# A four-layer graph network on one core: statistics and projection of the first layer done per edge, not per node

## What was changed

The e0 stage now also forms mean (with a running count's reciprocal, read from a new table as one broadcast row for each group), deviation and the projection, on each edge's running values instead of each node's final ones. The projected rows, 128 numbers wide, are stored, and n1 gathers them. The node's own part joins through a wider node weight (128x512 per tile in place of two smaller products). A new row stands for nodes without an edge. Counts and logarithms by edge are made once in the placement stage before e0.

```diff
-        e0_tab = dram("e0_tab", (NPAD + 1, 4 * D))
+        e0_tab = dram("e0_tab", (NPAD + 1, D))
+        inv_tab = dram("inv_tab", (GROUPS, ROWS))
...
+                    pe.matmul(ps[0][:, 0:3 * D], w_at[:, :], w_three[:, :, :].rearrange("p j n -> p (j n)"), start=True,
+                              stop=True).then_inc(mul, 1)
...
+                    v.wait_ge(kept_in, 16)
+                    v.tensor_tensor_scan(run_len[:, :], kept8[:, :], units[:, :], 0.0, ALU.mult, ALU.add)
+                    link(v.tensor_tensor_scan(unbroken[:, :], kept8[:, :], units[:, :], 1.0, ALU.mult, ALU.mult))
...
+                    link(v.scalar_tensor_tensor(out=edge_cnt[:, :], in0=unbroken[:, :], scalar=carry[:, 0:1],
+                                                in1=run_len[:, :], op0=ALU.mult, op1=ALU.add))
+                    v.sem_inc(carried, 1)
+                    v.reciprocal(edge_inv[:, :], edge_cnt[:, :]).then_inc(inv_made, 1)
...
-                    unrolled(gather)
+                    def add_bias(g, u, r):
+                        drained(pool, res_out, u, r)
+                        pool.sem_inc(sent, 1)
+                        ready(pool, mixed, g, TPG)
+                        pool.sem_inc(sent, 1)
+                        pool.tensor_tensor(res[:, u], mixed_rows[:, u], row_bc(c_post[:, :]), ALU.add).then_inc(res_there, 1)
+
+                    unrolled(gather, (3, add_bias))
...
-                    def turn_back(g, u, r):
-                        for q in range(4):
-                            pe.wait_ge(scanned[q], g + 2)
-                            passed(pe, taken[q], g)
-                            for k in range(TPG):
-                                ins = pe.transpose(pr[q][:, k * P:(k + 1) * P], run[q][:, u, k * P:(k + 1) * P],
-                                                   ident[:, :])
-                            ins.then_inc(back[q], 1)
-
-                    pipeline(pe, (1, messages), (0, turn_ea), (2, turn_back))
+                    def project(g, u, r):
+                        ready(pe, means, g)
+                        pe.wait_ge(scanned[3], g + 2)
+                        pe.wait_ge(scanned[2], g + 2)
+                        ready(pe, std_there, g)
+                        for k in range(TPG):
+                            if not (isinstance(g, int) and g == 0):
+                                pe.wait_ge(mixed, g * TPG + (k + 1 - TPG))
+                            for q, tile in enumerate((mean, run[3], run[2], std)):
+                                ins = pe.matmul(py[k][:, :], tile[:, u, k * P:(k + 1) * P],
+                                                w_agg[:, q, :, :].rearrange("p j n -> p (j n)"), start=(q == 0), stop=(q == 3))
+                            ins.then_inc(prod, 1)
+
+                    pipeline(pe, (1, messages), (0, turn_ea), (3, project))
...
+                        freed(v, mean_sqs, g)
+                        freed(v, prod, g, TPG)
...
-                    pipeline(v, (1, scans))
+                    def averages(g, u, r):
+                        landed(v, inv_in, u, r)
+                        v.wait_ge(scanned[0], g + 2)
+                        freed(v, squares, g)
+                        v.tensor_tensor(mean[:, u, :], run[0][:, u, :], inv[:, u, :], ALU.mult).then_inc(means, 1)
+                        v.wait_ge(scanned[1], g + 2)
+                        passed(v, var_there, g)
+                        v.tensor_tensor(mean_sq[:, :], run[1][:, u, :], inv[:, u, :], ALU.mult).then_inc(mean_sqs, 1)
+
+                    def variance(g, u, r):
+                        ready(v, mean_sqs, g)
+                        ready(v, squares, g)
+                        passed(v, floored, g)
+                        v.tensor_tensor(var[:, :], mean_sq[:, :], square[:, :], ALU.subtract).then_inc(var_there, 1)
+
+                    def mix(g, u, r):
+                        freed(v, res_there, g)
+                        for k in range(TPG):
+                            v.wait_ge(parted, g * TPG + (k + 1))
+                            v.scalar_tensor_tensor(out=mixed_rows[:, u, k, :], in0=py[k][:, 2 * D:3 * D],
+                                                   scalar=column(edge_alog, g, k), in1=part[:, u, k, :],
+                                                   op0=ALU.mult, op1=ALU.add).then_inc(added, 1)
+                        for k in range(TPG):
+                            v.wait_ge(added, g * TPG + (k + 1))
+                            v.tensor_tensor(mixed_rows[:, u, k, :], mixed_rows[:, u, k, :], py[k][:, 0:D], ALU.add)\
+                                .then_inc(mixed, 1)
+
+                    pipeline(v, (0, scans), (0, averages), (0, variance), (1, mix))
...
-                    def take_back(g, u, r):
-                        for q in range(4):
-                            ready(act, back[q], g)
-                            if q == 0:
-                                drained(act, res_out, u, r)
-                            act.copy(res[:, u, :, q, :], pr[q][:, :].rearrange("p (k d) -> p k d", k=TPG))\
-                                .then_inc(taken[q], 1)
+                    def deviation(g, u, r):
+                        ready(act, means, g)
+                        passed(act, var_there, g)
+                        act.activation(square[:, :], mean[:, u, :], ACT.Square).then_inc(squares, 1)
+                        ready(act, var_there, g)
+                        passed(act, std_there, g)
+                        act.activation(dev[:, :], var[:, :], ACT.Relu).then_inc(floored, 1)
+                        ready(act, floored, g)
+                        freed(act, prod, g, TPG)
+                        act.activation(std[:, u, :], dev[:, :], ACT.Sqrt, bias=eps[:, :]).then_inc(std_there, 1)
+
+                    def parts(g, u, r):
+                        freed(act, mixed, g, TPG)
+                        for k in range(TPG):
+                            act.wait_ge(prod, g * TPG + (k + 1))
+                            act.activation(part[:, u, k, :], py[k][:, D:2 * D], ACT.Copy, scale=column(edge_log, g, k))\
+                                .then_inc(parted, 1)
 
                     def store(g, u, r):
-                        ready(act, taken[3], g)
-                        act.dma_start(edge_rows_of(e0_tab, g), res[:, u, :, :, :].rearrange("p k q d -> p k (q d)"))\
-                            .then_inc(res_out[u], 16)
-
-                    pipeline(act, (1, gates), (0, take_ea), (3, store), (2, take_back))
-
-        def scalars(g, which):
-
-            s = nsc[:, g, which, :] if isinstance(g, int) else nsc[:, bass.ds(g, 1), which, :].rearrange("p o k -> p (o k)")
-            return bc(s, D)
+                        ready(act, res_there, g)
+                        act.dma_start(edge_rows_of(e0_tab, g), res[:, u, :, :]).then_inc(res_out[u], 16)
+
+                    pipeline(act, (1, gates), (0, take_ea), (1, deviation), (2, parts), (4, store))
...
+                    unrolled(gather_steps(pool, e0_tab, agg, last_i, got, sent, lambda p, g: freed(p, summed, g)))
...
-                        passed(pe, h0t_there, g)
-                        turn(pe, pt, h0[:, u], turned)
-
-                    def times_a(g, u, r):
+                        freed(pe, h0t_there, g)
+                        turn(pe, pt[u], h0[:, u], turned)
+
+                    def project(g, u, r):
                         ready(pe, h0t_there, g)
-                        passed(pe, a_biased, g)
+                        passed(pe, x1_there, g)
                         for k in range(TPG):
-                            ins = pe.matmul(pa[:, k * D:(k + 1) * D], h0t[:, u, k * P:(k + 1) * P], w_a[:, :],
-                                            start=True, stop=True)
-                        ins.then_inc(a_prod, 1)
-
-                    def turn_agg(g, u, r):
-                        for q in range(4):
-                            if q == 0:
-                                ready(pe, shifted, g)
-                            if q == 3:
-                                ready(pe, std_there, g)
-
-                            if q < 2:
-                                if not (isinstance(g, int) and g == 0):
-                                    pe.wait_ge(q_taken, g * 4 - 1 + q)
-                            else:
-                                pe.wait_ge(q_taken, g * 4 + q - 1)
-                            turn(pe, pq[q % 2], agg[:, u, :, q * D:(q + 1) * D], q_turned)
-
-                    def project(g, u, r):
-                        ready(pe, q_taken, g, 4)
-                        for k in range(TPG):
-                            if k == 0:
-                                passed(pe, x1_there, g)
-                            for q in range(4):
-                                pe.matmul(py[k][:, :], aggt[:, q, k * P:(k + 1) * P],
-                                          w_agg[:, q, :, :].rearrange("p j n -> p (j n)"), start=(q == 0), stop=False,
```

(158 more changed lines are left out.)

140 lines of the change are left out of this document (86 added, 54 removed).

## What the kernel has to compute

```python
h = relu(layernorm(x))
ea = edge_attr @ W_ee + b_ee
m = concatenate([h[dst], h[src], ea]) @ W_pre + b_pre          # one row per edge
cnt = segment_sum(1, dst); deg = max(cnt, 1)
mean = segment_sum(m, dst) / deg
mean_sq = segment_sum(m * m, dst) / deg
std = sqrt(relu(mean_sq - mean * mean) + 1e-5)
mx, mn = segment_max(m, dst), segment_min(m, dst)              # 0 without an edge
agg = concatenate([mean, mx, mn, std])
avg_log = mean(log(cnt + 1)); s_log = log(deg + 1)
scaled = concatenate([agg, agg * (s_log / avg_log), agg * (avg_log / s_log)])
x = x + (concatenate([h, scaled]) @ W_post + b_post) @ W_lin + b_lin
```

## Where the time went without the edit

| what | value |
|---|---|
| device time, median of 3 | 7280.06 us (7270.86 to 7281.01) |
| the profiled execution | 7284.73 us, span 7283.0 us |
| mean granted TensorE clock | 0.837 |
| projection of the four aggregates on TensorE (n1) | 1076.6 us busy |
| turning gathered rows and adding the edge part on TensorE (e0) | 141.2 + 223.7 us busy |
| turning the scans back on TensorE (e0) | 248.9 us busy |
| the two gates and the square on ScalarE (e0) | 63.8 + 62.6 + 58.5 us busy |
| the four scans on VectorE (e0) | 125.1 + 123.5 + 123.0 + 122.9 us busy |
| copy of the turned h0 out of PSUM on ScalarE (n1) | 58.1 us busy |
| gather of last-edge rows on GpSimd (n1) | 396.8 us busy, 392 instructions |

### Profiler output for the unedited kernel

One profiled execution on the slowest core, in us unless ns is written; L12 is line 12 of the kernel. 1 busy time (PEld: TensorE's weight loads), 2 busy tenths in 40 slices (PEclk: granted clock), 3 DMA queues, 4 the chain that ended last, 5 costly groups with the idle time before them and its releaser, 6 DMA issues. The chain is left out here.

```text
span 7283.0 us, 111461 instructions
## 1 busy us (share of the span) xinstructions
PE 5200.7 (71%) x26060; PEld 3869.0 (53%) x26060; DVE 4755.8 (65%) x13555; ACT 2623.2 (36%) x5500; POOL 3863.6 (53%) x3845
## 2 busy tenths in 40 slices
PE   3654888899999998886667667777466367466466
PEld 2443666566666665554445444444456356356455
DVE  5985777566666665333899978887279336246269
ACT  3552556333333333443222255555122123123122
POOL 0003666333333332776555467676775577676776
PEclk8886878899999999998888888888577568578578
DMA  4544666443434443343444466665478369479379
GB/s 161 173 159 85 198 198 204 148 138 128 137 130 136 132 134 106 121 122 108 129 148 148 152 198 204 204 205 180 132 222 243 102 180 282 125 197 286 109 203 262
DMA packets 1206407, 1206.93 MB, mean 166 GB/s; under 512 B 227819, under 2 KB 910595, under 8 KB 1205984
## 3 DMA queue, kind: packets, MB, share of 16 engines
q1 hardware_dynamic: 846624, 493.13, 24.2%
q0 software_dynamic: 144512, 337.01, 17.3%
q10 hardware_dynamic: 215040, 374.17, 13.7%
HBM read 647.14 MB, written 559.12 MB: 166 GB/s over the span
## 5 line engine op out<-in xcount | busy, mean ns | idle before, releaser
L1901 PE MATMUL p_acc<-p_ring,p_hot 128*128 x6272 | 1278.2, 375 | 873.2 <-ACT p_hot L1887 794.3
L1901 PEld LDWEIGHTS p_acc<-p_ring,p_hot 128*128 128x128 f32 x6272 | 1150.8, 263 | 1001.3 <-issue 991.0
L1871 POOL DMA_INDIRECT p_ring<-z_tab,r_src_i x1176 | 1124.9, 957 | 518.1 <-issue 336.9
L1887 ACT CAST p_hot<-m_s 128x512 f32<-128x512 uint8 x784 | 481.3, 618 | 1676.4 <-POOLq L1877 1459.9
L1213 PE MATMUL n_py<-r_w_agg,n_aggt 128*128 128x384 f32 x3136 | 1076.6, 487 | 1.1 <-DVE n_x L1268 1.1
L1213 PEld LDWEIGHTS n_py<-r_w_agg,n_aggt 128*128 128x128 f32 x3136 | 566.9, 191 | 311.9 <-ACT n_aggt L1298 1.3
L1157 POOL TENSOR_TENSOR n_xc<-n_x,r_c_post 128x512 f32<-128x512 f32 x98 | 125.2, 1277 | 894.5 <-DVE n_x L1256 894.4
L425 ACT ACTIVATE n_h<-n_x,n_ln_shift,n_ln_scale 128x128 f32<-128x128 f32 x1176 | 484.0, 481 | 221.2 <-DVE n_ln_shift L418 221.2
L447 POOL DMA_INDIRECT e_rows<-m_tab,r_src_i x392 | 370.3, 945 | 356.2 <-DVE e_scaled L1554 235.1
L447 POOL DMA_INDIRECT e_rows<-b_tab,r_src_i x392 | 425.7, 1086 | 248.7 <-issue 133.7
L1359 POOL DMA_INDIRECT dn_tab<-m_dlog,r_first_i x392 | 413.7, 1055 | 178.0 <-issue 119.3
(11 more groups left out here) (307 smaller groups left out, 11239.0 us busy)
## 6 DMA issues: line engine op xcount, KB each, us to landing
e_tab<-e_res ACTq DMA_DIRECT2D x98, 1024.0 KB
e_tab<-e_res ACTq DMA_DIRECT2D x98, 776.0 KB
z_tab<-p_z SPq DMA_DIRECT2D x294, 256.0 KB
h_tab<-n_h ACTq DMA_DIRECT2D x196, 256.0 KB, 3.6
n_h<-h_tab SPq DMA_DIRECT2D x196, 256.0 KB
y_tab<-p_total SPq DMA_DIRECT2D x196, 256.0 KB
p_y<-y_tab SPq DMA_DIRECT2D x196, 256.0 KB
n_x<-in_x SPq DMA_DIRECT2D x194, 256.0 KB
```

What stands on the lines that cost most here:

```text
L1871: pool.indirect_dma_start(out=self.ring[:, slot * D:(slot + 1) * D], out_offset=None, in_=self.table[:, :], in_offset=bass.IndirectOffsetO ...
L1887: act.copy(self.hot[:, t % TPG, :], s8[:, t, :]).then_inc(self.hot_there, 1)
L1901: ins = pe.matmul(self.acc[:, bass.ds(node * D, D)], self.hot[:, t % TPG, k * P:(k + 1) * P], self.ring[:, bass.ds(at[s] * D, D)], start=F ...
```

## Forecast, written ahead of the run

The prediction took each stage to be bound by a ring of dependent steps through the engines: 7,280 + 1,127 (edge) + 49 (node) + 15 (counts) = 8,470 us. It forecast 8,430 us, range 8,050 to 8,750.

## On the chip

The edit cost 15.3% of the run time.

The changed kernel takes 8393.1 us (median of 4 runs, 8386.8 to 8414.9) where the kernel before takes 7280.5 us in the same rounds: a ratio of 1.1529, 95% interval 1.1495 to 1.1562, slower by 1,113 us.

The account below looks back on a forecast made before the run.

Parts of the forecast that it names:

- Moved, not removed: Projection of the node stage: it moves to the edge stage at its full 4 x 2.75 = 11.0 us a group.
- The edge ring: Edge stage: projection, ScalarE's last step, next gates and square, attribute copy, next messages, one after another; 18.2 us a group.
- the case of a clock of 0.85: Edge stage: 19 us a group if TensorE's clock stays at 0.85.
- The node ring: Node stage: products, turning h0, copy, twelve parts, root, scale and four sums follow each other; 14.1 us at full clock, 16.3 taken.
- The sum: Whole kernel: 7,280 + 1,127 + 49 + 15 = 8,470 us.
- The 15 us for the counts by edge: Counts made once: they add about 15 us to the whole kernel.
- The edge term: Edge stage's share of the forecast: 98 x 11.5 = 1,127 us more.
- the node term: Node stage's share of the forecast: 98 x 0.5 = 49 us more.
- The strongest rival: Both stages: better overlap, edge at TensorE's 14.7 us, node at 7.3; 7,246 us; faster by over 0.2% given 4%.

## Afterwards

### Why the prediction was right, and which of its steps were off

**The main cause.** The changed kernel is 1,113 us slower because each of its two new stages is one ring of waits made by the order in which the engines take their steps. With only that order altered in both stages, and every instruction kept, it took 7328.0 us, 1,065 us less, and stood 0.6% above the kernel before (interval 0.4 to 0.7%). The edge stage's order accounts for 687 us, the node stage's for 382, each measured alone. The 687 us hang on one step: ScalarE's scaled copies of the projection's products out of PSUM (its "parts"), moved behind the next group's gates, square and attribute copy. In the altered order the move about cancels: compared with the kernel before, the edge stage goes from 6.7 to 13.1 us a group, about 630 us more in all, and the node stage from 15.8 to 9.8, about 580 us less. As built, the edge stage took 20.3 us a group and the node stage 13.7.

**Moved, not removed: held.** The prediction said that the projection of the four aggregates leaves the node stage and arrives undiminished in the edge stage. It does: there are 16 products of 128x384 for a group in both kernels, because there are as many groups of edges as of nodes. Once the edge stage was put in an order that keeps TensorE busy all the time, its period was 13.1 us, of which 10.3 are the projection. The prediction's price for it, 11.0 us, was 0.7 too high: the record of four products lasts 2.75 us, but the product behind them starts 2.58 us after their start, in the kernel before as in the changed one (10.3 us for the 16). The smaller rows took the traffic from 1,207 to 1,079 MB. Nothing shows a gain in time from it: DMA was busy 14% and 30% of the time in windows of the two stages as built.

**The edge ring: right in kind, too small.** The prediction saw that ScalarE, whose list has the projection's parts ahead of the next attribute copy, would hold TensorE up by 0.7 + 1.9 + 0.4 = 3.0 us; the trace shows 2.93 us at the same place. The Trainium skill, "PSUM — Partial Sum Buffer", section "Engine vs sequencer instructions", states that the queues of ScalarE, VectorE and GpSimd are strict FIFO; the trace agrees, since the 0.25 us copy started only after the part that had waited 2.21 us for the projection. The mis-sized term is the clock. The prediction took 18.2 us a group, and 19 as the case of a clock of 0.85. It measured 20.3 at a clock of 0.75, 98 x 2.1 = 206 us more than the term. In one turn of 20.5 us the gap was 2.9, the projection 12.8 and the messages (turning the gathered rows and adding the edge part) with the turning of the attributes 4.7; at full clock, with the parts moved behind the attribute copy, projection and messages took 10.3 and 2.8. So the lowered clock cost 4.5 us in that turn (20.5 less 2.9 less 13.1), and the sum at full clock would have been 16.0 us. The 0.85 was read from one stretch of the old edge stage, which had 0.76 to 0.85 in five stretches of 100 us, as if it belonged to the kind of work; it belonged to the gap. With the gap filled by products that nothing reads, the clock rose to 0.96 and the kernel took 8070.7 us, 322 us less with more work. With the gap gone it was 1.00, and the same instructions took 7706.3 us.

The Trainium skill, "TensorE: Matmul & The Clock Gate", section "What's actually happening", states that a gate passes TensorE's clock at 1.2 or 2.4 GHz according to how busy the engine has been. The trace agrees: the first product of a projection took 1.28 us from start to start and a later one 0.65 us, two levels that are a factor of two apart, and the mean clock was 0.75, 0.96 and 1.00 with idle stretches of 2.93, 0.35 and no us in a group.

**The node ring: right in kind, too large.** The prediction added products, turning h0, its copy, twelve parts, root and scale and four sums to 14.1 us at full clock (its terms make 13.8), and took 16.3 for a lowered one. The ring is there in that order, but it measured 13.7 us: the stage gained 207 us where a loss of 49 was forecast. The twelve parts were priced at 0.42 us each, 5.0 us, from a ScalarE instruction that writes a normalized tile; they took 3.0 us up to the start of the root behind them (3.22 to their own end). That is 2.0 of the 2.6 us by which the term was too large; 0.3 is the adding up, and the last 0.3 the clock, for which 2.2 us were allowed and 1.9 needed (products of 5.6 us where 3.7 were priced, at a clock of 0.76). The other steps took 5.05 us where 5.1 were priced. With TensorE's turning of h0 ahead of the products and ScalarE's norm ahead of the parts, and nothing else changed, the kernel took 8011.3 us and the period was 9.8.

**The sum.** It came to 8,470 us, and the forecast of 8,430, which the prediction gives without a reason for the 40 us between them, lies within 37 us of the measured 8393.1. That closeness is luck: two errors of opposite sign cancel. The edge term was 209 us too small (1,127 for 1,336), the node term 256 us too large (+49 for -207). Either error alone would have put the sum 200 to 260 us off, which the stated range of 8,050 to 8,750 still spans. The 15 us for the counts by edge, made once ahead of the edge stage, don't show: that stage's first scan starts at 649.8 us, before at 650.6, and at 655.7 in the kernel with both orders altered.

**The strongest rival.** It had both stages bound by an engine's work, at 14.7 and 7.3 us, and 7,246 us in all. (The 14.7 leaves out the 0.3 us for the attributes that the prediction names itself.) As built, neither stage was. In the altered order the edge stage is (13.1), the node stage still isn't (9.8), and the whole is 7328.0 us: no gain in that order either. There the node stage's products still wait for the last sum of the group before, 2.4 us idle in a group at a clock of 0.79. Whether the change would bring a gain without that wait is open; no run shows it.

### What to carry to other kernels

Before moving work between stages, write down each engine's list in order and ask of each step that waits what stands behind it. A copy of 0.25 us behind a wait for 10 to 13 us of products set the pace of the whole stage here, and an altered order of the same instructions was worth 1,065 us. Where TensorE does most of the work, price a gap at more than its length: here 2.9 us of idle time cost another 4.5 in slower work. And count what a move from nodes to edges leaves to do: here there are as many edges as nodes, and the 16 products of a group stayed 16.

### What the runs showed that was not expected

Work that nothing reads made the kernel faster. Four products of 128x384 for each group, 268.9 us busy in all, took 322 us off the time. The prediction had no such effect; it was forecast, at about 320 us, only once the trace of the changed kernel had shown the gap and the slower products behind it.

Twelve ScalarE activations of 128x128 from PSUM, with a scale by partition, took 3.22 us where they followed each other, 0.27 us each, while a single one of the same form that had waited took 0.37 us, and four that normalize 128x128 tiles took 1.65 us, 0.41 each.

The duration of a record is not the price of a step in a chain. The 16 accumulating products of 128x384 take 10.3 us where they follow each other with nothing between, 0.645 us each. In the old node stage four of them have a record of 2.75 us from 2002.41, but the products behind them start here:

```profile
2004.99 0.39 PE L1216 MATMUL n_py<-r_w_self,n_h0t 128*128 128x128 f32 x2
```

That is 2.58 us later, 0.645 us for each product too. Prices for a chain of work are better read from start to start.
